# The order in which the exponential writes its columns, in a fused group-norm and attention kernel

**Profiler page.** How to read it: one execution, slowest core, us unless ns; L and a number is a source line. 1 busy time by engine, 2 the same in 40 slices (tenths; PEclk the granted TensorE clock), 3 DMA queues, 4 the chain that set the end, 5 groups by cost and what they waited for, 6 DMA issues and landing times.

```text
span 1857.1 us, 25461 instructions
## 1 busy us (share of the span) xinstructions
PE 1813.1 (98%) x8732; PEld 1524.3 (82%) x8732; DVE 1635.9 (88%) x1690; ACT 1119.3 (60%) x1411; POOL 595.7 (32%) x291
## 2 busy tenths in 40 slices
PE   5799999999999999999999999999999999999997
PEld 4688888888888888888888888888888888888885
DVE  6789998989999898999889999899999889988874
ACT  2566566566566666666666666666666666666653
POOL 2333323333323333323333233333233333233300
PEclk8899999999999999999999999999999999999998
DMA  2345555545545544545544554544554544554453
GB/s 87 91 119 120 136 126 141 139 124 118 141 124 134 149 124 110 148 126 129 150 127 106 145 134 124 145 126 112 141 142 124 139 122 123 132 146 129 109 128 92
DMA packets 119222, 236.07 MB, mean 127 GB/s; under 512 B 11936, under 2 KB 12704, under 8 KB 119200
## 3 DMA queue, kind: packets, MB, share of 16 engines
q1 hardware_dynamic: 117264, 234.92, 49.8%
q10 hardware_dynamic: 1936, 0.85, 0.2%
HBM read 67.96 MB, written 33.55 MB: 55 GB/s over the span
## 4 chain that ended last, share of the span: by engine, by line
PE 95%; DVE 2%; ACT 1%; DMA 1%; POOL 0%; issue 0%; ACTq 0%; SPq 0%; DVEq 0%
PE scores L337 37%; PE sums L359 12%; PE sums L361 12%; PE sums L360 12%; PE stage L320 4%; PE stage L321 3%; PE stage L322 3%; PE stage L308 3%; PE stage L310 3%; PE stage L309 3%; PE stage L292 1%; DVE blocks L600 1%; DMA rel_sb<-in_L_conv_rel_w 1%; ACT probs L458 0%; DVE neg_max L605 0%; ACT probs L463 0%
## 5 line engine op out<-in xcount | busy, mean ns | idle before, releaser
L600 DVE STREAM_TRANSPOSE blocks<-probs 128x1024 f32<-128x1024 f32 x256 | 520.1, 2032 | 101.5 <-ACT probs L463 100.0
L458 ACT ACTIVATE probs<-scores,neg_max 128x1024 f32<-128x1024 f32 x256 | 285.2, 1114 | 235.3 <-DVE neg_max L605 234.6
L722 POOL TENSOR_TENSOR u_lo<-u_sum,u_hi 128x512 fp32r<-128x512 f32 x126 | 163.3, 1296 | 799.9 <-ACT u_hi L432 799.9
L359 PE MATMUL sums<-pt_hi,v_hi 128*128 128x512 f32 x1024 | 399.8, 390 | 8.3 <-DVE resid L616 6.4
L360 PE MATMUL sums<-pt_lo,v_hi 128*128 128x512 f32 x1024 | 399.5, 390 | 0.0
L361 PE MATMUL sums<-pt_hi,v_lo 128*128 128x512 f32 x1024 | 399.4, 390 | 0.0
L590 DVE TENSOR_TENSOR pt_lo<-pt_raw,pt_hi 128x1024 fp32r<-128x1024 f32 x256 | 330.9, 1293 | 37.4 <-ACT pt_hi L452 36.7
L463 ACT ACTIVATE probs<-probs,row_inv 128x1024 f32<-128x1024 f32 x256 | 295.0, 1152 | 74.8 <-DVE row_inv L610 74.8
L605 DVE TENSOR_REDUCE neg_max<-scores 128x1 f32<-128x1024 f32 x256 | 312.2, 1219 | 28.5 <-PE scores L337 25.8
L337 PE MATMUL scores<-z_hi,u_hi 128*128 128x512 f32 x1024 | 321.7, 395 | 2.0 <-DVE u_lo L576 2.0
L337 PE MATMUL scores<-z_lo,u_hi 128*128 128x512 f32 x1024 | 319.1, 392 | 0.0
(11 more groups left out here) (57 smaller groups left out, 2281.6 us busy)
## 6 DMA issues: line engine op xcount, KB each, us to landing
pt_raw<-blocks SPq DMA_DIRECT2D x512, 256.0 KB, 4.7
front<-in_x SPq DMA_DIRECT2D x32, 1024.0 KB, 8.1
resid<-in_x SPq DMA_DIRECT2D x64, 512.0 KB, 5.5
out<-resid SPq DMA_DIRECT2D x63, 512.0 KB, 5.1
out<-resid SPq DMA_DIRECT2D x2, 256.0 KB, 2.1
wq_sb<-in_L_conv_Wq ACTq DMA_DIRECT2D x1, 256.0 KB, 6.1
wk_sb<-in_L_conv_Wk ACTq DMA_DIRECT2D x1, 256.0 KB, 8.0
wv_sb<-in_L_conv_Wv ACTq DMA_DIRECT2D x1, 256.0 KB, 9.5
```

The lines of the kernel that those rows point to most:

```text
L359: pe.matmul(sums[:, c, :], v_hi[:, t, w], pt_hi[:, slot, j, :], start=(t == 0), stop=False)
L458: act.activation(probs[:, s % 2, :], scores[s % 2][:], ACT.Exp, bias=neg_max[:, s % 2:s % 2 + 1], accum_out=row_sum[:, s % 2:s % 2 + 1]).t ...
L600: dve.transpose(blocks[:, slot, :, :, at], probs[:, s % 2, :].rearrange("p (t r q) -> p q t r", q=QUADS, r=Q32)).then_inc(turned, 1)
L722: pool.tensor_tensor(u_lo[:, m, at], u_sum[:, c % 2, :], u_hi[:, m, at].bitcast(F32), ALU.subtract).then_inc(u_ready, 1)
```

**Timings so far.**

| What | Value |
|---|---|
| Median of 3 runs | 1857.3 us (1854.95 to 1857.74) |
| The profiled execution, its time | 1858.92 us |
| Its span, first to last instruction | 1857.1 us |
| TensorE busy | 1813.1 us, 98% |
| VectorE busy | 1635.9 us, 88% |
| ScalarE busy | 1119.3 us, 60% |
| GpSimd busy | 595.7 us, 32% |
| Mean granted TensorE clock | 0.989 of full speed |

**Task.**

```python
xn = group_norm(x, groups=16)
q, k, v = Wq @ xn + bq, Wk @ xn + bk, Wv @ xn + bv
scores = q.T @ k + (rel_h + rel_w).T @ q        # 1024 x 1024
attention = softmax(scores, axis=-1)
out = x + v @ attention.T
```

**Modification.** The exponential writes its tile with the columns regrouped: the four sets of columns that are 4 apart lie one after the other, 256 elements each. It still reads the scores in order, so its successive writes go to four places 256 elements (1 KiB) apart in turn. The transpose then reads each block's 32 columns from consecutive addresses. The normalisation between them works in place and is indifferent to the order.

```diff
-                act.activation(probs[:, s % 2, :], scores[s % 2][:], ACT.Exp, bias=neg_max[:, s % 2:s % 2 + 1],
+
+                by_block = probs[:, s % 2, :].rearrange("p (q t r) -> p t r q", q=QUADS, r=Q32)
+                act.activation(by_block, scores[s % 2][:].rearrange("p (t r q) -> p t r q", q=QUADS, r=Q32), ACT.Exp, bias=neg_max[:, s % 2:s % 2 + 1],
                                accum_out=row_sum[:, s % 2:s % 2 + 1]).then_inc(exp_done, 1)
...
                 dve.transpose(blocks[:, slot, :, :, at],
-                              probs[:, s % 2, :].rearrange("p (t r q) -> p q t r", q=QUADS, r=Q32)).then_inc(turned, 1)
+                              probs[:, s % 2, :].rearrange("p (q t r) -> p q t r", q=QUADS, r=Q32)).then_inc(turned, 1)
```

**Forecast.** TensorE, busy 98%, was taken as the bound, a VectorE and ScalarE loop close behind; 0.83 us off each transpose and about 0.8 us more on each exponential roughly cancel, in the first and last image too: 1858 us, range 1850 to 1900 us.

**After the run.** The kernel needs nearly the same time, 0.41% more.

The changed kernel took 1863.97 us (median of 5 runs, 1863.34 to 1865.71) against 1857.3 us: slower by a ratio of 1.0041, 95% interval 1.003 to 1.0052. The profiled execution's span is 1863.9 us against 1857.1 us.

A forecast was written before the change was run, and what follows sets the result against it.

The forecast's parts named there:

- the range: Whole kernel: forecast time between 1850 and 1900 us, around 1858 us.
- the likeliest case: Loop at each tile: exponential's loss and transpose's gain cancel, TensorE remains the bound, 1858 us; chance within 0.2% 0.42.
- a loop of VectorE and ScalarE stands close under it: Steady part: row maximum, exponential, reciprocal, normalise, transpose close once per score tile, with next to no slack under TensorE.
- The transpose falls to about 1.2 us: VectorE's transpose, 2032 ns, reads contiguous words after the change: 0.83 us off the loop at each of 256 tiles.
- The exponential rises by about 0.8 us: ScalarE's exponential, 1114 ns: if its scattered writes lose what VectorE's scattered reads lose, it gains about 0.8 us.
- the strongest way to the slower side: Exponential loses over about 0.83 + 0.09 us, loop bounds; at 1.1 us, 0.2 us late a tile, about 1900 us.
- The slack, which the prediction read from VectorE's waits for scores: Loop under TensorE: VectorE waits for scores 19.0 us between 200 and 1700 us, about 0.7 us per 56 us image.
- its own slack of 0.09 us: The loop's slack at one tile, from VectorE's waits for fresh scores: 0.09 us a tile, about 0.7 us an image.
- the prediction's sum: Loop at each tile: exponential's loss beyond 0.83 + 0.09 us is lateness; at 1.1 us, 0.2 us a tile, 1.4 an image.
- six transposes and six exponentials: Chain in first and last image, where TensorE waits: free scattered writes give 5.0 us, 1852 us; a 0.8 us loss gives nothing.

**Why the range held and the likeliest case did not.**

The main cause of the measured outcome: the exponential, writing single words 1 KiB apart, takes 2137 ns instead of 1114 ns, and it stands in a loop of VectorE, ScalarE and the block moves (the DMAs that carry transposed blocks between partitions) whose period was only 0.42 us an image under TensorE's. The transpose returns 0.79 us a tile, which is not enough: the loop rose to 56.26 us an image, 0.245 us over TensorE's 56.015 us. With the exponential writing consecutive words, and reading scattered ones from PSUM instead, the kernel took 1853.1 us against 1857.33 us. With one VectorE sum on the loop 1.0 us shorter and the scattered writes kept, it took 1858.52 us, and TensorE was the bound again.

Point by point:

- TensorE is the bound, and a loop of VectorE and ScalarE stands close under it. Right. With TensorE relieved (one of the three products of the scores left out, which spares it 7.3 us an image) the kernel before fell by only 15 us, to 55.59 us an image. The prediction has this loop close at every tile, through every exponential; it does not, as told below.
- The transpose falls to about 1.2 us, 0.83 us a tile. Right: 1242 ns, 0.79 us.
- The exponential rises by about 0.8 us, so that the two cancel. This is the step that failed, by its size: it rose by 1.02 us in its mean and by 0.94 us on the chain, where its accumulator read is counted with it (1.21 to 2.15 us). The forecast of 1858 us rests on this step; the measured 1863.97 us is the case that the prediction named as the strongest way to the slower side.
- That case was priced at 0.2 us late at each tile, all eight tiles of the image, with 1900 us. The mechanism was right and its size was not. The slack, which the prediction read from VectorE's waits for scores as 0.7 us an image, was 0.42 us. And the change adds not 1.86 us an image (8 x 0.233, with the measured losses) but 0.53 us with TensorE relieved, 56.12 against 55.59 us. With the measured losses and its own slack of 0.09 us the prediction's sum gives 0.14 us late a tile, 37 us in all, or about 1894 us. That the range held is therefore owed to its width as well.
- The chain passes six transposes and six exponentials in the first and the last image, worth 5.0 us if the writes were free. Right: with the exponential reading scattered words and writing consecutive ones the kernel gained 4.2 us, and nothing in the images between (56.013 against 56.015 us an image).

Why only 0.53 us: the loop does not pass every exponential. The pages of the two kernels with TensorE relieved give the chain that ended last by line, first the kernel before, then the changed kernel:

```profile
DMA pt_raw<-blocks 9%; DVE pt_lo L590 8%; DVE blocks L600 8%; ACT probs L463 7%; DVE neg_max L605 7%; SPq L206 6%; ACT pt_hi L452 6%; ACT probs L458 5%; DVE resid L616 4%; DVE u_sum L571 4%; DVE front L551 2%; DVE part L538 2%; DVE part L542 2%; DVE v_lo L582 2%; DVE row_inv L610 2%
ACT probs L460 24%; DMA pt_raw<-blocks 9%; ACT probs L465 7%; DVE neg_max L607 7%; SPq L206 6%; DVE blocks L602 5%; DVE resid L618 4%; DVE u_sum L573 4%; ACT pt_hi L452 3%; DVE front L553 2%; DVE part L540 2%; DVE part L544 2%; DVE v_lo L584 2%; ACT z_hi L423 2%; DVE row_inv L612 1%
```

By these shares, at 1.21 and 2.15 us each, the chain passes about 76 of the 256 exponentials in the first and about 207 in the second (an estimate). In the first it goes at many tiles through VectorE's subtraction for the low part instead (pt_lo, 8%), beside which the exponential is hidden. In both it leaves the tiles for the block moves, and an exponential is left out there. One such place in the changed kernel, with TensorE's full work (start us, us, what):

```profile
994.80 1.17 DVE blocks L602
...
998.46 5.26 DMA pt_raw<-blocks
...
1003.88 0.05 ACT pt_hi L452
...
1004.85 2.14 ACT probs L460 x2
```

The row maximum and the exponential of the tile between the transpose at 994.80 and the exponential at 1004.85 are not on the chain.

Tile by tile: the time from the exponential's start to the reciprocal's start was taken at each tile of the image in the two kernels with TensorE relieved (means of 20 images). At five tiles the step from one row maximum to the next grew by 0.11 to 0.17 us, as 0.94 - 0.78 says. At the other three it did not grow. The starts of VectorE's and ScalarE's work in the kernel before show two kinds of tile; first VectorE, then ScalarE:

```profile
1000.34 1.38 DVE L590 TENSOR_TENSOR pt_lo<-pt_raw,pt_hi 128x1024 fp32r<-128x1024 f32 x1 [0.51 <-ACT pt_hi L452]
1001.64 0.15 DVE L610 RECIPROCAL row_inv<-row_sum 128x1 f32<-128x1 f32 x1
...
1007.78 1.21 DVE L590 TENSOR_TENSOR pt_lo<-pt_raw,pt_hi 128x1024 fp32r<-128x1024 f32 x1
1009.13 0.16 DVE L610 RECIPROCAL row_inv<-row_sum 128x1 f32<-128x1 f32 x1
```

```profile
1000.22 1.10 ACT L458 ACTIVATE probs<-scores,neg_max 128x1024 f32<-128x1024 f32 x1
...
1007.89 1.12 ACT L458 ACTIVATE probs<-scores,neg_max 128x1024 f32<-128x1024 f32 x1 [0.68 <-DVE neg_max L605]
```

At the later tile the reciprocal waits for the exponential, 1007.89 to 1009.13, 1.24 us. At the earlier one VectorE's subtraction beside it, itself late because of ScalarE's high part, ends last, and the reciprocal comes 1.42 us after the exponential's start. After the change both are bound by the exponential (first VectorE, then ScalarE):

```profile
1007.01 0.16 DVE L612 RECIPROCAL row_inv<-row_sum 128x1 f32<-128x1 f32 x1 [0.68 <-ACT probs L460]
...
1014.82 0.16 DVE L612 RECIPROCAL row_inv<-row_sum 128x1 f32<-128x1 f32 x1 [1.08 <-ACT probs L460]
```

```profile
1004.85 2.13 ACT L460 ACTIVATE probs<-scores,neg_max 128x1024 f32<-128x1024 f32 x1
...
1012.64 2.14 ACT L460 ACTIVATE probs<-scores,neg_max 128x1024 f32<-128x1024 f32 x1 [0.68 <-DVE neg_max L607]
```

That is 2.16 and 2.18 us: 0.74 us more at the earlier tile, less than the transpose gives back, and 0.94 us more at the later one. Two of the three tiles that did not grow are of the earlier kind, the second (1.44 to 2.11 us in the means) and the seventh (1.52 to 2.17 us). At the third of them, the sixth tile, the exponential itself had to wait less: it starts 1.74 us after the row maximum before and 1.55 us after. ScalarE's high part, which comes ahead of it there, is held up by the block moves in both traces; that the shorter transposes make these land earlier is argued, not shown by a run.

Left open: with its full work on TensorE the changed kernel's period is 56.26 us, and 56.12 us with TensorE relieved. What of TensorE's work costs the loop that 0.14 us was not tried. If it costs the loop of the kernel before as much, the slack there was nearer 0.28 us than 0.42 us; no run tells.

**What to carry to other kernels.**

An operand walk that is rearranged to spare one engine is paid for by the engine at the other end of it: price both ends, and put the hops where a read or write takes them for nothing, here ScalarE's read of PSUM. When the bound engine is 98% busy, look at what runs just under it: the kernel before, with the bound engine spared some work, shows that loop's own period and so the room there is. A longer operation on a loop counts only where it ends last; beside a second engine's work of the same length part of it is hidden, so count the tiles at which it is waited for.

**What the runs showed of the hardware.**

ScalarE's exponential of 128 x 1024 float32 took 1114 ns with consecutive writes to SBUF and 2137 ns with single words going to four places 1 KiB apart in turn: 1.0 ns more for each column, more than the 0.77 ns a column that VectorE's transpose loses by reading single words 16 bytes apart (2032 against 1242 ns). The Trainium skill, "Vector Engine (DVE) Microarchitecture Reference", section 5.2 "Measured stream behaviour on trn2", says that a VectorE port keeps its full rate only while its words come in adjacent pairs. The transposes of these traces agree; of ScalarE the section says nothing on this, and the 1.0 ns above is what the runs show.

ScalarE read PSUM 16 bytes apart at no price: 1115 against 1114 ns. The Trainium skill, "PSUM — Partial Sum Buffer", section "Specifications (TRN2)", says that any access pattern of PSUM that is not contiguous slows matmuls significantly. The read here is ScalarE's and shows no such price; no run here tries a matmul that writes PSUM with gaps.

The scattered writes did not disturb TensorE: with them in place, and the loop shortened by 1.0 us, TensorE's period was 56.013 us an image against 56.015 us before. One of VectorE's low-part subtractions took 2.2 us in 30 of the 32 images of the changed kernel, instead of 1.2 to 1.5 us. All 30 run while GpSimd multiplies by the reciprocal standard deviation; in the last image, where GpSimd has no such work, the one at the same tile took 1.20 us. At one of the 30 GpSimd starts at 567.80 us and the subtraction runs from 568.83 to 571.02 us; in the kernel before the two start at 564.32 and 566.13 us and the subtraction ends at 567.55 us, after 1.42 us. In both it ends 3.2 us after GpSimd's start, so what differs is how early it begins. What the two engines share no run tested. At that tile the reciprocal came as long after the exponential's start as at the others (2.20 against 2.18 us), so it cost nothing there.
